# Mixture-of-experts and adaptive-layer kernel: part of the last stage worked into the expert stage, with a shallower load ring

**Profiler page.** The page is one execution under the profiler, slowest core; times in us unless marked ns, Lnnn a source line. Parts: engine busy times, 40 slices in busy tenths (PEclk is TensorE's granted clock), DMA queues, the critical chain, the costliest instruction groups (busy, mean ns, idle before and its releaser), DMA issues. The chain is left out here.

```text
span 525.5 us, 10384 instructions
## 1 busy us (share of the span) xinstructions
PE 499.7 (95%) x2412; PEld 332.3 (63%) x2413; DVE 347.2 (66%) x1082; ACT 121.3 (23%) x277; POOL 152.8 (29%) x178
## 2 busy tenths in 40 slices
PE   6999999999999987999999999999997599999996
PEld 5999999999954433444444444444445477777774
DVE  3688888888865637574443545443346499999996
ACT  3233333334411101111111111111123112222220
POOL 9144444444446222232333232332223000000000
PEclk9999999999998998999999999999998989999999
DMA  4979978999766795556666656565435988988522
GB/s 118 286 206 306 299 255 274 345 362 319 211 179 204 221 269 140 137 145 176 181 174 172 166 162 178 173 188 146 141 111 202 334 312 277 291 286 276 204 83 100
DMA packets 91440, 113.06 MB, mean 215 GB/s; under 512 B 25438, under 2 KB 62222, under 8 KB 90372
## 3 DMA queue, kind: packets, MB, share of 16 engines
q1 hardware_dynamic: 73200, 71.26, 47.9%
q0 software_dynamic: 11664, 36.24, 18.9%
q10 hardware_dynamic: 6536, 5.10, 3.6%
HBM read 67.55 MB, written 46.52 MB: 217 GB/s over the span
## 5 line engine op out<-in xcount | busy, mean ns | idle before, releaser
L1190 PE MATMUL bank<-we,lT 128*128 x536 | 235.4, 600 | 4.5 <-DVE ring_a L929 4.5
L1190 PEld LDWEIGHTS bank<-we,lT 128*128 128x128 f32 x536 | 102.4, 192 | 132.8 <-issue 132.6
L540 POOL DMA_INDIRECT pairs_d<-ring_b,pair_i x71 | 70.7, 995 | 166.2 <-DVE pair_i L918 97.9
L929 DVE TENSOR_TENSOR ring_a<-bank,be_bc 128x512 f32<-128x512 f32 x71 | 49.0, 691 | 104.0 <-PE bank L1190 59.2
L1163 PE MATMUL bank<-wconv,phases 128*128 128x128 f32 x768 | 91.4, 276 | 0.7 <-ACT phases L566 0.7
L619 ACT ACTIVATE ring_b<-ring_a 128x512 f32<-128x512 f32 x71 | 44.8, 631 | 201.2 <-DVE ring_a L929 185.8
L1163 PEld LDWEIGHTS bank<-wconv,phases 128*128 128x128 f32 x768 | 88.7, 192 | 0.9 <-ACT phases L566 0.9
L523 POOL DMA_INDIRECT lists_d<-token_list,row_i x64 | 62.9, 982 | 83.3 <-DVE row_i L839 48.4
L915 DVE STREAM_TRANSPOSE lT<-xt 128x512 f32<-128x512 f32 x71 | 49.9, 703 | 10.5 <-DMA keys<-lists_d 8.9
L1257 PE MATMUL bank<-wq,high 128*128 128x512 f32 x128 | 38.9, 427 | 3.4 <-PEq L1205 3.4
L1151 PE MATMUL bank<-wg,lT 128*128 128x136 f32 x256 | 37.4, 289 | 1.1 <-DVE partial L810 1.1
(11 more groups left out here) (194 smaller groups left out, 401.7 us busy)
## 6 DMA issues: line engine op xcount, KB each, us to landing
xt<-lists_d SPq DMA_DIRECT2D x284, 64.0 KB
xt<-in_x SPq DMA_DIRECT2D x60, 256.0 KB
we<-pairs_d SPq DMA_DIRECT2D x28, 512.0 KB, 5.0
we<-in_L_ffn_W_e SPq DMA_DIRECT2D x8, 1024.0 KB
out<-orow_list SPq DMA_DIRECT2D x32, 256.0 KB, 3.7
lists_d<-orow_list SPq DMA_DIRECT2D x8, 257.0 KB
be_bc<-in_L_ffn_b_e ACTq DMA_DIRECT2D x4, 512.0 KB
words<-pairs_d POOLq DMA_DIRECT2D x4, 512.0 KB, 5.4
```

What stands on the lines that cost most here:

```text
L540: pool.indirect_dma_start(pairs_d, bass.IndirectOffsetOnAxis(ap=pair_i[:, s % DR:s % DR + 1], axis=0), ring_b[:, s % U, :], None, bounds_c ...
L929: dve.tensor_tensor(ring_a[:, j % 2, :], ps_exp[j % 2][:, :], be_bc[:, bass.ds(expert, 1), :].rearrange("p a n -> p (a n)"), ALU.add).then ...
L1190: mm = pe.matmul(ps_exp[j % 2][:, :], lT[:, j, p * P:(p + 1) * P], we[:, bass.ds(expert, 1), p, :].rearrange("m a n -> m (a n)"), start=(p ...
```

**Timings so far.**

| quantity | value |
|---|---|
| median of three runs | 529.42 us (529.12 to 530.06) |
| profiled execution, its own time | 527.31 us |
| span in the profile | 525.5 us |
| TensorE busy | 499.7 us (95%) |
| VectorE busy | 347.2 us (66%) |
| ScalarE busy | 121.3 us (23%) |
| GpSimd busy | 152.8 us (29%) |

**Task.**

```python
# layer 0: grouped convolution plus context, then the two best of 8 experts
h = conv1d(x, L0_cond_weight, kernel=9, groups=4) + (cond @ c_weight.T)[:, :, None] + fside[None, :, None]
top_idx = top_k(h @ W_gate + b_gate, 2)
y = relu(einsum('bsd,edh->bseh', h, W_e) + b_e)          # 512 x 512 weights for each expert
x = x + take(y, top_idx).mean(axis=2)
# layer 1: a 32 x 32 mixing of the rows of each sample, then a linear layer with int4 weights
att = softmax(mlp(cond))
m = einsum('boi,bih->boh', einsum('bk,koi->boi', att, weight), x) + (att @ bias_k)[:, :, None]
x = x + m @ (scales * q - zeros) + bias
```

**Patch.** The linear product, the bias terms, the final sum and the store of groups 0 and 1 are done inside the expert stage (slots 38 to 44, stores at SyncE's steps 56 and 57), `y` is prepared there for groups 0 to 5 and mixed for groups 0 to 3. Group 2's linear product stands on TensorE right after slot 66. After the expert stage, `x` and `pairs` are loaded three groups ahead in place of four and eight. The x tiles of the prepared groups are loaded at slots 16 to 19 and the mixing weights after slots 9 to 23, where both were issued together at slot 8. The first eight slots take one block of every expert that has a full one, chosen after eleven groups of stage one instead of fifteen, so that `filled_by` is smaller. TensorE's and most of ScalarE's slots are unrolled.

```diff
@@ -31,12 +31,14 @@
 U = 4
 XR = 4
 FR = 8
+DEPTH = 3
 DR = 8
 LK = L + 2
 NO_PAIR = 1 << 20
 EARLY = 8
 AHEAD = 4
-PRIMED = 4
+PRIMED = 6
+FINISHED = 2
 BLOCKS = N * C // P
 RS = B + 2
 RK = 2 * B + 6
...
-        lo1, hi1 = U, NG // 2
+        lo1, hi1 = U, 3 * U
         mlp_first = NG - 2 * U
         snap = hi1
         counted = snap - 1
-        N_EARLY = 19
+        N_EARLY = 28
         lo2, hi2 = 2 * U, NT // U * U - 2 * U
 
         block = ctx.enter_context(nc.Block())
 
         def filled_by(g):
 
-            return EARLY + E * (g + 2)
+            return EARLY + E * (max(g, 1) + 1)
 
         def y_of(g):
 
-            return htok[:, g, :] if g < PRIMED else y_t[:, g % U, :]
+            return htok[:, g % U, :] if g < PRIMED else y_t[:, g % U, :]
+
+        def lin_of(g):
+
+            return ps_lin[g if g < FINISHED else (g - FINISHED) % U][:, :]
...
@@ -435,11 +445,23 @@
                                      ).then_inc(list_in[ja], 16)
                     sp.dma_start(keys[:, ja, :], lists_d[bass.ds(row, P), L:LK]).then_inc(list_in[ja], 16)
 
-            for s in range(-U, lo2):
+            for s in range(-U, 20):
                 list_step(s, s % U)
-            for g in range(PRIMED):
-                sp.dma_start(htok[:, g, :], x_g[g]).then_inc(x3_in[g % XR], 16)
-            stepped(sp, list_step, lo2, lo2, hi2 - U, NT - U)
+                if s >= 16:
+                    g = s - 16
+                    sp.dma_start(htok[:, g, :], x_g[g]).then_inc(x3_in[g % XR], 16)
+            stepped(sp, list_step, 20, 20, hi2 - U, hi2 - U)
+
+            def store_out(g):
+                sp.wait_ge(out_ready, g + 1)
+                sp.dma_start(out_g[g], orow[:, g % 2, :]).then_inc(out_out[g % 2], 16)
+
+            for s in range(hi2 - U, NT - U):
+                list_step(s, s % U)
+                if s < hi2 - U + FINISHED:
+                    g = s - (hi2 - U)
+                    store_out(g)
+                    sp.dma_start(htok[:, g, :], x_g[g + U]).then_inc(x3_in[g % XR], 16)
 
             def load_x(a):
                 sp.dma_start(xt[:, a % XR, :], x_g[a]).then_inc(x3_in[a % XR], 16)
@@ -448,27 +470,25 @@
                 sp.dma_start(found[:, a % FR, :, :], pairs_g[a]).then_inc(pairs_in[a % FR], 16)
 
             sp.wait_ge(lT_ready, NT)
-            for g in range(PRIMED, PRIMED + XR):
-                load_x(g)
+            load_x(PRIMED)
             sp.wait_ge(exp_done, NT)
-            for g in range(PRIMED, PRIMED + FR):
-                if filled_by(g - 1) < NT:
-                    for i, done in enumerate(result_out):
-                        sp.wait_ge(done, 16 * len(range(i, min(filled_by(g), NT), U)))
+            for g in range(PRIMED, PRIMED + DEPTH):
+                for i, done in enumerate(result_out):
+                    sp.wait_ge(done, 16 * len(range(i, min(filled_by(g), NT), U)))
                 load_pairs(g)
+                if g + 1 < PRIMED + DEPTH:
+                    load_x(g + 1)
 
             def row_step(g, j):
-                sp.wait_ge(out_ready, g + 1)
-                sp.dma_start(out_g[g], orow[:, j % 2, :]).then_inc(out_out[j % 2], 16)
-                a, b = g + PRIMED + XR, g + PRIMED + FR
-                if live(a, NG):
-                    sp.wait_ge(ya_ready, a - XR + 1)
+                store_out(g)
+                a = g + PRIMED + DEPTH - FINISHED
+                if a < NG:
+                    wait(sp, ya_ready, a - XR + 1)
                     load_x(a)
-                if live(b, NG):
-                    sp.wait_ge(y_ready, b - FR + 1)
-                    load_pairs(b)
-
-            unrolled(row_step, 0, NG)
+                    wait(sp, y_ready, a - FR + 1)
+                    load_pairs(a)
+
+            unrolled(row_step, FINISHED, NG)
             for s in out_out:
                 sp.wait_ge(s, 16 * (NG // 2))
 
...
@@ -651,31 +673,40 @@
                     act.dma_start(bias_bc[:, :], bias.rearrange("(a n) -> a n", a=1).to_broadcast((P, L))).then_inc(q_in, 16)
                 if s == 6:
                     store_mix()
-            for s in range(lo2, 12):
+            for s in range(lo2, 28):
                 step2(s, s % U)
-                if s == 8:
-                    load_mix()
-            def step3(g, j):
-                if live(g, NG):
-
-                    wait(act, terms_done, g + 1)
-                    act.copy(token_rows[0:RS, g * P:(g + 1) * P], ps_terms[j % 2][0:RS, 0:P]).then_inc(thigh_ready, 1)
-                a = g + 1
-                if live(a, NG):
-
-                    ja = (j + 1) % 2
-                    wait(act, mixed_done, a + 1)
-                    wait(act, lin_done, a - 1)
-                    act.copy(high[:, ja, :], ps_mix[ja][:, :]).then_inc(high_ready, 1)
-
-            stepped(act, step2, 12, 12, hi2, hi2)
-            for s in range(hi2, NT):
+                if s == 9:
+                    load_mix_bias()
+                if s in (11, 15, 19, 23):
+                    load_mix((s - 11) // 4)
+
+            def cast_terms(g):
+
+                act.wait_ge(terms_done, g + 1)
+                act.copy(token_rows[0:RS, g * P:(g + 1) * P], ps_terms[g % 2][0:RS, 0:P]).then_inc(thigh_ready, 1)
+
+            def cast_high(g):
+
+                act.wait_ge(mixed_done, g + 1)
+                wait(act, lin_done, g - 1)
+                act.copy(high[:, g % 2, :], ps_mix[g % 2][:, :]).then_inc(high_ready, 1)
+
+            for s in range(28, NT):
                 step2(s, s % U)
-                if s == 60:
-                    step3(-1, U - 1)
-                if s == 63:
-                    step3(0, 0)
-            unrolled(step3, 1, NG)
+                if s in (37, 39):
+                    cast_high((s - 37) // 2)
+                    cast_terms((s - 37) // 2)
+                if s in (49, 51):
+                    cast_high((s - 45) // 2)
+                    cast_terms((s - 45) // 2)
+                if s == 68:
+                    cast_high(4)
+            cast_terms(4)
+            cast_high(5)
+            for g in range(5, NG):
+                cast_terms(g)
+                if g + 1 < NG:
+                    cast_high(g + 1)
 
 
         @block.vector
...
@@ -858,6 +889,11 @@
             def early_wait():
                 dve.wait_ge(early, n_early[0])
 
+            def early_prefix(k):
+
+                early_wait()
+                early_op(dve.tensor_tensor(prefix[:, k + 1, E:], prefix[:, k, E:], prefix[:, k, E - (1 << k):2 * E - (1 << k)], ALU.add))
+
             def early_table(step):
 
                 if step == 0:
...
+                if step == 2:
                     early_wait()
-                    early_op(dve.tensor_tensor(prefix[:, k + 1, E:], prefix[:, k, E:], prefix[:, k, E - (1 << k):2 * E - (1 << k)], ALU.add))
-                if step == 5:
+                    early_op(dve.tensor_scalar(early_first[:, :], early_f[:, :], 1.0, None, ALU.min))
+                    early_wait()
+                    early_op(dve.tensor_tensor(prefix[:, 0, E:], early_f[:, :], early_first[:, :], ALU.subtract),
+                             dve.scalar_tensor_tensor(early_step[:, :], early_first[:, :], 1.0, one_row[:, 0:E], ALU.mult, ALU.mult, accum_out=firsts[:, :]))
+                if step in (3, 4, 5):
+                    early_prefix(step - 3)
+                if step == 6:
+                    early_wait()
+                    early_op(dve.scalar_tensor_tensor(early_room[:, :], prefix[:, 3, E:], firsts[:, 0:1], prefix[:, 0, E:], ALU.add, ALU.subtract))
+                    early_wait()
+                    early_op(dve.tensor_scalar(early_room[:, :], early_room[:, :], -1.0, float(EARLY), ALU.mult, ALU.add))
+                if step == 7:
+                    early_wait()
+                    early_op(dve.scalar_tensor_tensor(early_room[:, :], early_room[:, :], 0.0, prefix[:, 0, E:], ALU.max, ALU.min))
+                    early_wait()
+                    early_op(dve.tensor_tensor(early_taken[:, :], early_room[:, :], early_first[:, :], ALU.add),
...
-            def step3(g, j):
...
+            def final_add(d):
+
+                dve.wait_ge(biased_done, d + 1)
+                wait(dve, out_out[d % 2], d // 2 * 16)
+                dve.tensor_tensor(orow[:, d % 2, :], lin_of(d), y_of(d), ALU.add).then_inc(out_ready, 1)
+
+            def add_first_pair(a):
+
+                dve.wait_ge(x3_in[a % XR], ring_count(a, a % XR, XR))
+                dve.wait_ge(pairs_in[a % FR], (a - PRIMED) // FR * 16 + 16)
+                wait(dve, out_ready, a - 3)
+                dve.tensor_tensor(y_t[:, a % U, :], xt[:, a % XR, :], found[:, a % FR, 0, :], ALU.add).then_inc(ya_ready, 1)
+
+            def scale_lin(c):
+
+                dve.wait_ge(lin_done, c + 1)
+                dve.tensor_tensor(lin_of(c), lin_of(c), scale_bc[:, :], ALU.mult).then_inc(scaled_ready, 1)
+
+            def add_second_pair(a):
+
+                dve.wait_ge(ya_ready, a + 1)
 ```

(233 more changed lines are left out.)

**Effect.** Run time went down by 2.5%.

The changed kernel took 515.74 us (median of four runs, 515.56 to 516.36); the kernel before took 529.27 us beside it. The ratio is 0.975 (95% interval 0.9726 to 0.9774), a gain of 13.5 us.

The account below looks back on a forecast made before the run. TensorE was taken to bound the expert stage, so only idle time at the seam could be won: 32.86 - 20.6 - 7.0 = 5.3 us, less 1.2 and 0.5, leaves 3.6 us; forecast 525.8 us, range 522.0 to 529.3.

Parts of the forecast that it names:

- the long wait at the seam: TensorE's 6.55 us wait between expert and last stage, from a store of 8.73 us; loading three groups ahead removes the crowd.
- the spread of the early loads: Loading x and mixing weights over several expert-stage slots: counted as nothing, because TensorE had no idle time there.
- the time from the last product to group 7's mixing: Between expert and last stage: about 20.6 us forecast, in place of 32.86 us before.
- The seam: Passage from expert stage to last stage: forecast to gain 32.86 - 20.6 - 7.0 = 5.3 us, before deductions.
- 13.0 us from the last product to the landing of the last scatter: After the expert stage: kept unchanged, since unused slots still pass through every engine; group 7's pairs need that scatter.
- the slow restart: TensorE between the stages, idle some 6 us waiting for group 7, restarts slowly: 1.2 us taken off the gain.
- The work moved into the expert stage: Two groups' work done before the last product moves that product back by 7.0 us.
- stalls: Inserted work holding up the expert stage: 0.5 us taken off the gain.
- The case made for the other side: Inserted expert-stage steps delay products over half a microsecond in each of ten slots, restart still slow: about 531 us; slower 0.12.

**Why the prediction missed.**

The prediction was 525.8 us with a range of 522.0 to 529.3; the kernel took 515.74 us. It had the direction, and it had the reason for the long wait at the seam between the expert stage and the last stage: a store behind the loads of eight groups. Two of its terms were wrong: it put the spread of the early loads at nothing, and it made the time from the last product to group 7's mixing 4 us too long.

- **The main cause.** The gain of 13.5 us is that of two small edits to the loads. Spreading the x and mixing-weight loads, done alone on the kernel before, took it from 528.72 to 523.47 us; loading x and pairs three groups ahead, in place of four and eight, on top of that took it to 515.30 us, the time of the whole change (515.74 us). Taken out of the whole change, the spread cost 5.0 us (520.74 us) and the depth 9.6 us (525.39 us). The groups that the change finishes and prepares in addition in the expert stage, the earlier choice of the first slots and most of the unrolling, which the kernel of 515.30 us lacks, added nothing that these runs can see.
- **The spread was counted as nothing, "because TensorE had no idle time there". This step failed.** The spread loads the x tiles of the first groups and the mixing weights a few at a time in place of all at slot 8. It was worth 5.2 us. The kernel before showed 1.78 and 2.71 us of idle TensorE ahead of the products of slots 11 and 12, and beside them VectorE's transposes waiting 3.40 and 3.62 us for list rows. What delayed the rows was 1 MB of x and the mixing weights, all issued at slot 8: from 183 to 202 us the DMA engines were 0.97 busy, and after the change 0.70. Of the 5.2 us, 3.2 are TensorE's idle time. Most of the rest goes with its granted clock, which was 0.84 from 200 to 210 us before and 1.00 after: between 201 and 203 us, shortly behind the wait of 2.71 us, it was 0.50, the lower of its two levels (1.2 GHz). The 90 us window from which the prediction read a full TensorE began 85 us behind this place.
- **Neither load alone did it.** With the weights back at slot 8 the kernel lost nothing that can be told, with x back 2.0 us, with both 5.0 us. x stands ahead of the list rows of slot 12 in SyncE's queue, so it puts off their issue: it came at 191.60 us with x alone back and at 188.31 us with the weights alone. With the weights beside them the rows are longer under way: they were there 2.97 us behind their last issue with x alone, 4.86 us with the weights alone, 5.82 us with both. The Trainium skill says on the page "DMA: Bandwidth & Descriptors", section "Issuing engines are not separate DMA queues", that transfers issued by different engines run on the same 16 DMA engines and interleave; the trace agrees, as x went through SyncE's queue and the weights through ScalarE's, and together they raised the share from 0.78 and 0.85 to 0.97.
- **The seam was right in kind and too small: -16.3 us where -12.3 was forecast.** **This step failed too, in its size.** The forecast put group 7's mixing 20.6 us after the end of the last product; it came 16.5 us after it (397.22 to 413.76). It had kept 13.0 us from the last product to the landing of the last scatter, of which 4.91 us were the scatter's own. But this time was itself measured in a crowd of loads that the change takes away. The scatter now lands 2.11 us after its issue, with nothing else moving, and the 13.0 us are 10.45. With eight groups ahead in the changed kernel it took 2.63 us, again with next to nothing moving (0.01 MB). Where loads at some 400 GB/s were still running at its issue it took 4.91 us (the kernel before), 5.26 us (with the spread loads alone) and at most 4.67 us (with three groups ahead as well). So the quick ones are the kernels with the moved groups, at either depth. Group 7's pairs then took 4.0 us from issue (407.80) to VectorE's sum (411.80), where 5.5 was allowed. The Trainium skill, on the same page in the section "Anatomy of one DMA", gives a transfer from GpSimd a fixed cost of about 2.0 us besides its bytes; the 2.11 us of this scatter agree (its slot is unused, and the trace shows 0.00 MB moved while it is under way), and the 4.91 and 5.26 us beside running loads do not.
- **The idle time left was put at some 6 us and the slow restart at 1.2 us.** The idle time was 4.00 us, in pieces of at most 1.65 us, and from 385 to 430 us the granted clock was 1.00, where it had been 0.89. From group 7 to the end the last stage still took 1.8 us longer than before; 1.1 us of it is that group 8 came 4.60 us behind group 7 and not 3.51. Another 0.5 us is that the next groups followed every 3.67 us: 3.51 us, by which the prediction priced a group, is the pace of four groups behind the long wait, and the kernel before, too, ran the rest at 3.67.
- **The work moved into the expert stage cost what was said.** 7.5 us were forecast (7.0 of two groups' work and 0.5 of stalls); the stretch from slot 15 to the last product grew by 7.96 us. TensorE stayed full there. The case made for the other side, that the inserted steps would hold up the products by over half a microsecond in each of ten slots (about 531 us), did not show.
- **Why the moved groups earn nothing.** This is a reading of the traces. Moved groups take work from behind the last product, but the last scatter does not land earlier (at 407.67 us with the groups moved, by 403.16 us in the kernel with the spread loads and three groups ahead), and it is the work behind the last product that hides it. In the kernel with the spread loads and three groups ahead, which has four groups prepared and none finished, TensorE was idle for 3.40 and 0.77 us at the seam, 4.17 in all; with the groups moved, for 1.65, 0.45, 1.17 and 0.73 us, 4.00 in all. The idle time changed its place. With eight ahead, the seam had 10.70 us of it without the moved groups and 12.86 us with them, because the late store holds up VectorE all the same (7.30 and 8.04 us of TensorE's wait). Without the moved groups, three ahead took 6.5 us off the idle time; the granted clock from 385 to 430 us, 0.89 with eight ahead and 1.00 with three, goes with the rest of the 8.2 us.

What stays open: that running loads delay the scatter is read from where it was quick and where it was slow, and was not tried by itself. Whether the three-ahead depth alone, without the spread, brings its full 8.2 us was not run. The depth of x, the depth of the pairs and the order of the two (x and pairs in turn, in place of all x first) were changed together, so their shares are not known; that the store's wait goes with them is shown.

**What to carry to other kernels.**

A ring that is filled as deep as the buffers allow puts all its loads ahead of the next store on the same queue: at a seam between stages, load what the next steps need and no more. Loads that are needed much later belong in slots where the DMA engines have room; several that each cost little (here 0 and 2.0 us) can together delay the rows that the tensor engine is waiting for (5.0 us). Before filling idle time with moved work, ask whether that work was already covering another wait.

**What was not expected of the hardware.**

Two loads interacted: alone they cost 0 and 2.0 us, together 5.0 us, as the DMA share of the stretch rose to 0.97. And one GpSimd scatter took 2.11 us to land with no other transfer in flight, but 4.91 and 5.26 us with loads at some 400 GB/s beside it.
